# Spare TensorE products at stage heads, a later turn of the second token group, and an output bias per token tile

**Profile.** How to read it: one execution, slowest core, us unless ns; L and a number is a source line. 1 busy time by engine, 2 the same in 40 slices (tenths; PEclk the granted TensorE clock), 3 DMA queues, 4 the chain that set the end, 5 groups by cost and what they waited for, 6 DMA issues and landing times. The chain is left out here.

```text
span 1675.4 us, 29359 instructions; the slowest of 8 cores (1640.4 to 1675.4 us)
## 1 busy us (share of the span) xinstructions
PE 1461.0 (87%) x11516; PEld 1035.3 (62%) x11528; DVE 1040.9 (62%) x2002; ACT 852.9 (51%) x1607; POOL 359.4 (21%) x402
## 2 busy tenths in 40 slices
PE   5999999999995887669756998898898798999997
PEld 4999999999984735447411222222223387899986
DVE  4777777777655435445457888888840544666652
ACT  3777777777664310024111777777764231444452
POOL 3233333323224311214310120000000201232320
PEclk9999999999997775567765999999986899899998
DMA  2101101000000000000124000000000002222310
GB/s 100 39 8 32 39 9 37 33 32 2 1 1 1 29 17 3 3 7 0 54 74 143 8 22 24 25 25 25 2 2 7 0 1 76 76 77 76 88 39 7
DMA packets 23994, 52.13 MB, mean 31 GB/s; under 512 B 9001, under 2 KB 11561, under 8 KB 21298
## 3 DMA queue, kind: packets, MB, share of 16 engines
q1 hardware_dynamic: 23858, 50.26, 9.6%
HBM read 47.81 MB, written 2.23 MB: 30 GB/s over the span
## 5 line engine op out<-in xcount | busy, mean ns | idle before, releaser
L1972 DVE TENSOR_REDUCE ga5m_nm<-ga5m_M 128x1 f32<-128x1024 f32 x256 | 303.3, 1219 | 75.2 <-PE ga5m_M L1878 74.9
L1955 ACT ACTIVATE ga5m_pr<-ga5m_E 128x1024 f32<-128x1024 f32 x341 | 262.8, 812 | 158.4 <-PE ga5m_E L1903 158.4
L1878 PE MATMUL ga5m_M<-ga_K,ga_Q 48*128 48x512 bf16 x512 | 185.8, 426 | 33.8 <-DMA ga_Q<-ga_qs 18.6
L1903 PE MATMUL ga5m_E<-ga_Q,ga_K 51*128 51x512 bf16 x512 | 179.8, 412 | 31.4 <-ACT ga5m_pr L1955 22.6
L1927 PE MATMUL ga5m_O<-ga5m_pr,ga_Vx 128*32 128x256 f32 x2048 | 176.9, 435 | 0.5 <-DVE ga_AO L1988 0.5
L278 POOL TENSOR_TENSOR all_X<-all_X,at_part 128x512 f32<-128x512 f32 x64 | 82.6, 1290 | 266.4 <-ACT at_part L462 266.4
L1903 PEld LDWEIGHTS ga5m_E<-ga_Q,ga_K 51*128 51x128 bf16 x512 | 36.5, 95 | 165.6 <-ACT ga5m_pr L1955 95.2
L589 DVE CUSTOM_DVE_ANT_0 at_S<-at_S,at_cap 128x128 f32<-128x128 f32 (+7 forms) x128 | 97.4, 761 | 19.2 <-PE at_S L322 19.2
L1927 PEld LDWEIGHTS ga5m_O<-ga5m_pr,ga_Vx 128*32 128x32 f32 x2048 | 47.2, 116 | 89.9 <-issue 59.9
L470 ACT ACTIVATE at_prob<-at_S,at_nmin 128x128 f32<-128x128 f32 (+7 forms) x128 | 94.8, 740 | 1.8 <-DVE at_nmin L589 1.8
L1209 DVE TENSOR_TENSOR ff_hf<-ff_sil,ff_up 128x512 f32<-128x512 f32 (+1 forms) x56 | 36.3, 648 | 93.4 <-ACT ff_sil L1109 93.3
(11 more groups left out here) (457 smaller groups left out, 4223.3 us busy)
## 6 DMA issues: line engine op xcount, KB each, us to landing
at_raw<-in_pack SPq DMA_DIRECT2D x8, 1027.0 KB, 6.2
at_slope<-in_slopes SPq DMA_DIRECT2D x16, 512.0 KB, 4.9
at_raw_qk<-in_qk SPq DMA_DIRECT2D x16, 256.0 KB, 5.2
at_raw_vo<-in_vo SPq DMA_DIRECT2D x16, 256.0 KB, 5.1
ga_Q<-ga_qs SPq DMA_DIRECT2D x16, 192.0 KB
ga_Q<-ga5m_mpart SPq DMA_DIRECT2D x192, 1.0 KB, 1.7
at_traw<-in_gu SPq DMA_DIRECT2D x8, 256.0 KB, 3.0
ga_Q<-ga_qs SPq DMA_DIRECT2D x16, 128.0 KB
```

What stands on the lines that cost most here:

```text
L1878: mm = nc.tensor.matmul(Mb[i % 2][:, x * 512:(x + 1) * 512], Q[n % SLOTS][0:FULL, qh, slot, q0:q0 + P], K[n % SLOTS][0:FULL, x * 512:(x + ...
L1903: mm = nc.tensor.matmul(Eb[:, e % 3, :], K[n % SLOTS][rows, kt * P:(kt + 1) * P], Q[n % SLOTS][rows, qh, j % 2 * 2 + j // 2, :], start=Tru ...
L1955: nc.scalar.activation(pr[:, a % NR:a % NR + b - a, :].rearrange("p a n -> p (a n)"), Eb[:, a % 3:a % 3 + b - a, :].rearrange("p a n -> p ...
L1972: nc.vector.tensor_reduce(nm[h % 2][:, r:r + 1], Mb[i % 2][:, :], AX.X, ALU.max, negate=True).then_inc(m_read, 1)
```

**Timings so far.**

| | us |
|---|---|
| median of 3 runs (lowest, highest) | 1662.33 (1659.49, 1721.72) |
| profiled execution, its own time | 1677.14 |
| its span, slowest core (0) | 1675.4 |
| spans of the eight cores | 1640.4 to 1675.4 |
| TensorE matmul busy, core 0 | 1461.0 (87%) |
| VectorE busy | 1040.9 (62%) |
| ScalarE busy | 852.9 (51%) |
| GpSimd busy | 359.4 (21%) |

**Task.**

```python
# layer 0
logits = einsum(q, k) * rsqrt(128)            # 16 heads of 128, causal
attn = softmax(logits) @ v
out = attn @ w_o + b_o                        # the output bias
k = rope(x @ Wk.T); v = x @ Wv.T              # delta rule: 32 steps of 16 tokens
...
gate, up = split(x @ ternary(w_gate_up).T)    # feed-forward, 256 -> 1024 -> 256
y = rms_norm(silu(gate) * up) @ ternary(w_proj).T
# layer 1: grouped attention with rope, feed-forward with Hadamard-folded
# weights, attention with alibi slopes, feed-forward
```

**Patch.** A helper `spare` issues products of the constant `group` with itself, bf16, 512 columns, whose result nothing reads. It is called at the end of the first attention (9), and at the head of the last attention (14), of each feed-forward (18, and 6 behind the first turn), of each rotary stage (18 and 6), and of each projection (14 with normalisation, 6 without). The second group of a feed-forward is turned at f = 5 and copied at 6 and 7. The bias is added to one token tile at each of the eight steps of the last head, behind that tile's earlier adds, and the last head's adds wait for it.

```diff
--- before.py
+++ after.py
@@ -74,6 +74,14 @@
 
         self.ctx.callback(self.clear)
         return self.ctx.enter_context(self.nc.Block())
+
+
+def spare(nc, bank, consts, count):
+
+    group = consts["group"]
+    for _ in range(count):
+        nc.tensor.matmul(bank[:, 0:4 * P].rearrange("p (a n) -> p a n", n=P), group[:, :],
+                         group[:, :].unsqueeze(1).broadcast_to([P, 4, P]), start=True, stop=True)
 
 
 def causal_attention(nc, name, X, consts, pack, cap_dram, out_bias=None, ternary=None):
@@ -275,25 +283,31 @@
                     pool.wait_ge(o_out, i)
                     if i > 4:
                         pool.wait_ge(added, i - 4)
+                    if out_bias is not None and n == PER_B - 1:
+                        pool.wait_ge(bias_done, 2 * g + 2)
                     nc.gpsimd.tensor_tensor(X[:, t:t + 2, :], X[:, t:t + 2, :], part[(i - 1) % 2][:, :, :],
                                             ALU.add).then_inc(added, 1)
 
-            def add_bias():
-                pool.wait_ge(cap_in, 32)
-                pool.wait_ge(low_done, low_no["c", PER_B // 2 - 1, 0])
-                pool.wait_ge(xn_done, BATCH * QT)
-                pool.wait_ge(added, PER_B * 4)
-                for t in range(NT):
-                    nc.gpsimd.tensor_tensor(X[:, t, :], X[:, t, :], bsum[:, :], ALU.add).then_inc(bias_done, 1)
+            def add_bias(t, adds):
+                if t == 0:
+                    pool.wait_ge(cap_in, 32)
+                    pool.wait_ge(low_done, low_no["c", PER_B // 2 - 1, 0])
+                    pool.wait_ge(xn_done, BATCH * QT)
+                pool.wait_ge(added, adds)
+                nc.gpsimd.tensor_tensor(X[:, t, :], X[:, t, :], bsum[:, :], ALU.add).then_inc(bias_done, 1)
 
             inverse_std(0)
             prescale(0)
             for what in ("qk0", "v", "qk1", "o") + (("bv",) if out_bias is not None else ()):
                 low(0, what)
+            adds = 0
             for U in range(0, LAST + 1):
                 for x in others(U - 1):
                     take(x)
+                    adds += x[0] == "o"
                 n, u = divmod(U, QT)
+                if out_bias is not None and n == PER_B - 1:
+                    add_bias(u, adds)
                 m = n // 2 + 1
                 if BATCH > 1 and n == PER_B - 2 and u == 1:
                     inverse_std(1)
@@ -309,9 +323,6 @@
                         low(m, "o")
                         if (m, "bv") in w_no:
                             low(m, "bv")
-            if out_bias is not None:
-                add_bias()
-                pool.wait_ge(bias_done, NT)
 
         @block.tensor
         def _(pe):
@@ -411,6 +422,8 @@
                     if pos[x] >= 4:
                         ready(pe, order[pos[x] - 4])
                     (turn if x[0] == "t" else use)(x).then_inc(full, 1)
+            pe.wait_ge(exp_done, NU)
+            spare(nc, S[0], consts, 9)
 
         @block.scalar
         def _(act):
@@ -874,6 +887,7 @@
                 use(x).then_inc(full, 1)
 
 
+            spare(nc, S[0], consts, 14)
             pe.wait_ge(sel_in, 16)
             for u in range(SLOTS):
                 for j in range(HALF):
@@ -1082,8 +1096,10 @@
                                           start=(j == 0), stop=True, skip_group_check=True)
                 mm.then_inc(ss_done, 1)
 
+            spare(nc, yp[0], consts, 18)
             turn(0, 0)
             turn(0, 1)
+            spare(nc, yp[0], consts, 6)
             if convert is not None:
                 pe.wait_ge(act_conv, len(convert) - POOL_PART)
                 pe.wait_ge(pool_conv, POOL_PART)
@@ -1095,7 +1111,7 @@
                         project(g - 1, f)
                     if rms and g >= 1 and f == 2:
                         sums(g - 1)
-                    if g + 1 < NG and f == 4:
+                    if g + 1 < NG and f == 5:
                         turn(g + 1, 0)
                         turn(g + 1, 1)
 
@@ -1133,8 +1149,8 @@
                     silu(g, f)
                     if g or f:
                         high(*divmod(g * FC + f - 1, FC))
-                    if g + 1 < NG and f in (5, 6):
-                        x_high(g + 1, f - 5)
+                    if g + 1 < NG and f in (6, 7):
+                        x_high(g + 1, f - 6)
             high(NG - 1, FC - 1)
 
         @block.gpsimd
@@ -1255,8 +1271,8 @@
                             moments(g + 1)
                         if f in (2, 3):
                             normalise(g + 1, (2 * f - 4, 2 * f - 3))
-                        if f in (5, 6):
-                            x_low(g + 1, f - 5)
+                        if f in (6, 7):
+                            x_low(g + 1, f - 6)
                     if rms and g >= 1 and f == 3:
                         mean_square(g - 1)
                     add = scaled_add if rms else plain_add
@@ -1463,7 +1479,9 @@
                                               wv[:, c, :], start=(c == 0), stop=(c == DC - 1))
                 mm.then_inc(va_done, 1)
 
+            spare(nc, pa[0], consts, 18)
             turn(0)
+            spare(nc, pa[0], consts, 6)
             pe.wait_ge(w_in, 16 * (1 + len(jobs)))
             if split:
                 pe.wait_ge(v_in, 16)
@@ -1649,6 +1667,7 @@
                                                   w[:, c, :], start=(c == 0), stop=(c == DC - 1))
                     mm.then_inc(y_done, 1)
 
+            spare(nc, yp[0], consts, 14 if norm else 6)
             turn(0)
             pe.wait_ge(w_in, 16)
             for g in range(NG):
```

**Effect.** The kernel now needs 1.1% less time.

| | us |
|---|---|
| changed kernel, first four timed executions, lowest | 1640.04 and 1644.77 |
| kernel before beside it, lowest | 1659.11 and 1659.49 |
| ratio of times | 0.9892, 95% interval 0.985 to 0.9934 |
| the same pair on another chip | 0.9915, 95% interval 0.9876 to 0.9955 |
| profiled execution, its own time / span of slowest core (3) | 1640.04 / 1638.3 |

So the change makes the kernel about 1% faster: 0.9892 x 1660.9 (median before) is 1643 us, inside the predicted 1634 to 1663. The ratios compare only executions in which neither die ran at a much lower granted clock (two of the four of the changed kernel did, with 1754.25 and 1783.03 us), so the plain medians (1699.51 us for the changed kernel, 1660.91 us before) are not compared.

What follows compares the result with a forecast made beforehand. The prediction took TensorE, busy 87% of the span, as the engine to watch, waiting and then running at its lower clock at stage heads. Sum: 1662.3 - 12.5 - 5 + 4 = about 1649 us, range 1634 to 1663.

Steps and rivals of the forecast that it cites:

- all three terms: Spare products at stage heads minus 12.5 us, bias adds spread over the last head minus 5, later turn plus 4.
- The savings: Warm stage heads through spare products, 12.5 us, and bias adds taken off the path behind the last attention add, 5 us.
- the loss: Turning the feed-forwards' second group later lengthens waits at the group border: 4 us lost in three feed-forwards.
- The main cause: Spare products fill TensorE's gaps at seven stage heads and keep or raise its clock: 1.8 us each, 12.5 us in all.
- the seven stages for which a gap had been counted: Four feed-forwards, two rotary stages and the normalised projection, whose heads have a TensorE gap: 1.8 us saved at each.
- The bias per token tile: Eight bias adds on GpSimd after the last attention add, 5.48 us, leave the path when spread over the last head: minus 5 us.
- The later turn of the second group: In feed-forwards, transposes wait about 1.2 us less, but border waits grow to about 3.3 us or appear (2.7): 4 us lost.
- the slow side: Cold spare products at 0.43 us each and group-border waits that drop the clock again: about 1668 us; no separate chance given.
- 1.8 us a head rather than 2.3: A cold head costs some 2.3 us; 1.8 counted, since some spare products begin cold and overrun the wait a little.
- the way to a slower kernel: At heads, 18 cold spare products last 7.7 us against 5.3; border waits drop the clock: about 1668 us, no separate chance.

**Why the prediction was right.**

The forecast was 1649 us (1634 to 1663), within 2%; the kernel came to 1643 us by its ratio of 0.9892 (0.985 to 0.9934). The signs of all three terms were right. The savings came out at 13.8 and 4 to 7 us (12.5 and 5 forecast), the loss at 6 to 8 (4 forecast), so a part of the errors cancelled, and by luck: the three terms gave -13.5 us, the parts measured one by one -15.2 us (below). Sizes below are medians of the spans of undisturbed cores, that is, of cores whose mean granted clock lay less than 0.012 below the highest of that kernel.

**The main cause is the spare products.** They were forecast to save 12.5 us by keeping TensorE's clock up at the heads of the stages. With them alone, undisturbed cores took 1633.8 us against 1647.6 us before: 13.8 us less (the ratio of times was 0.9953, 0.9917 to 0.999). With all the rest of the change but without them, the ratio to the kernel before was 0.9999 (0.9982 to 1.0015). Where they work can be read at the first feed-forward: eight transposes in 1.10 us instead of 1.97, first products 0.23 us apart instead of 0.43. On cores that never fell to a granted clock of 0.81, the seven stages for which a gap had been counted became shorter by 1.3 to 3.1 us each with the spare products alone, 14.8 us together, where the forecast had counted 1.8 each. And each core's time at the lower clock level, 301 to 351 us before, was 231 to 245 us with the spare products alone and 308 to 321 us with all the rest of the change but without them.

**The bias per token tile: forecast 5 us, measured 4 to 7.** It took 5.8 us out of TensorE's idle time in front of the first feed-forward (13.69 to 7.87 us). Alone it brought 4.0 us on undisturbed cores (a ratio of 0.9982, 0.9948 to 1.0017, which can't be told from none), beside the spare products 7.2 us (1633.8 to 1626.6), because without it TensorE stood idle for 6.43 us, and the spare products then ran cold for 6.65 us instead of 4.04 and held up the transposes.

**The later turn of the second group: forecast as a loss of 4 us, measured as 6 to 8. This is the step that was mis-sized.** The forecast had added up waits: one step more in front of the transposes shortens theirs, the copies behind the last silu lengthen that at the border of the groups. These were right one by one: the wait ahead of the turn shrank by 1.2 us (3.4 to 2.2), at the border it grew from 1.1 or 1.2 to 3.1 us (forecast 3.3), and in the third feed-forward 2.6 us appeared (forecast 2.7). Added up they make 3.8 us, the 4 of the forecast. What the sum left out is what such a wait does to the clock, and so to the products behind it, which then run cold, at the lower clock level: TensorE's products were 0.43 us apart again (in the first feed-forward eight of them took 3.3 to 3.6 us on all eight cores, instead of 2.0), and the stretch of 7.2 us that follows the third border had a mean granted clock of 0.76, where the same stretch with the turn at f = 4 had 1.00. For the third feed-forward that makes 4.0 us in all, 2.6 of wait and 1.4 of cold products, and 2.2 us in each of the first two, of which the waits are 0.6. With only the turn put back, undisturbed cores took 1626.6 us instead of 1632.4. The prediction had named this falling clock as part of the way to the slow side and put it at nothing in its sum.

**Where the spares overran, it was seen coming.** The forecast took 1.8 us a head rather than 2.3 because some spare products would begin cold. In the third feed-forward of the changed kernel the 18 took 5.3 to 7.0 us on all eight cores, and the transposes started 0.5 to 0.9 us later than before (2.2 us on core 0). In the last feed-forward the 18 took 4.04 us on three cores and 6.5 to 6.8 us on five, and on those the transposes started 2.4 to 2.7 us later than before, which ate all that the warm products gave back there and 0.5 to 0.9 us more.

**The rivals.** That the spare products merely fill idle time and the bias makes the gain is ruled out by the ratio of 0.9999 without them and of 0.9982 with the bias alone. That the later turn helps, since it takes a wait from the front of the turn, is ruled out by the 6 us that putting it back saves. Of the way to a slower kernel, at 1668 us, one half came true, the clock that falls at the borders. The other, spare products that run cold at the heads, did not in four of the seven: in the first and second feed-forward and both rotary stages the 18 took 4.04 us on all eight cores.

**What is left open.** The sum of the parts on undisturbed cores, -13.8, -7.2 and +5.8, is -15.2 us; the timed ratios say -18 us for one pair of measurements and about -14 us on another chip, and the intervals of both hold the -15. The spare products alone measured 13.8 us on undisturbed cores and 7.8 us (1.7 to 13.8) by the ratio, which goes by the slowest core. In every profiled execution but the first of the changed kernel the slowest core had stretches at a granted clock of 0.81. They came with and without the spare products (up to 151 us on a core before, up to 148 us with the spare products alone, up to 147 us in the changed kernel measured again); whether the spare products make them longer or more frequent is not shown, and what sets them off was not tried.

**What to carry to other kernels.**

Products of constants at the head of a stage pay when TensorE waits there for other engines and real products follow: some 13.8 us over the heads of this kernel, for up to 18 products of 0.22 us each at a head. They should be over before the real work is ready, counted at the cold pace (18 took up to 7.0 us in the changed kernel), so remove what keeps the engine idle in front of them first, as the bias adds here. And when moving a hand-over later, price the wait at the place where it comes out, and the clock behind that wait too: 2.6 us of waiting cost 4.0.

**What the runs showed of the hardware that was not expected.**

- A wait of 2.61 us on TensorE was followed by a lowered clock (0.76 over the next 7.2 us on core 0 of the changed kernel), and the products there went cold 1 us after they had resumed. Behind a wait of 3.08 us they were cold at once on 15 of 16 cores and borders (first and second feed-forward of the same execution), and warm on one (core 3, second). And a wait of 3.4 us in front of the transposes, with warm dense work before it, was followed by cold ones (1.84 to 1.97 us) on seven cores and by warm ones (1.09 us) on one, in the same execution of the kernel with the turn put back. The length of a wait alone does not say how the work behind it runs.
- The same 18 spare products, in the same place of the same execution, took 4.04 us on three cores and 6.5 to 6.8 us on the five others (last feed-forward of the changed kernel): whether a head is cold differs from core to core. What decides it was not tried.
- A granted clock of 0.81 over stretches of dense work, on two cores of a die while the two others stayed at 1.00 (cores 6 and 4 of the kernel before, 545 to 575 us). The Trainium skill, "TensorE: Matmul & The Clock Gate", Part 1, describes a peak-current limiter at 13/16 of the clock (81.2%) that takes a whole die once three of its cores run dense matmuls. The level agrees, and in that execution so does the extent on the first die, whose four cores had about 150 us of it each. On the second die it does not: cores 6 and 7 had 70 us, cores 4 and 5 none, and the measurement decides.
